# Two self attentions row-tiled, and an attention over queries with negated scores, in a twelve-stage perceiver on one core

### What does this kernel compute?

```python
# layer 1, cross: softmax over the queries (axis=1), H = 16 heads of D = 8
q = (queries @ Wq + bq).reshape(N, L, H, D)        # N = 16, L = 64
k = (keys @ Wk + bk).reshape(N, S, H, D)           # S = 128
v = (values @ Wv + bv).reshape(N, S, H, D)
sm = jnp.einsum('nlhd,nshd->nlhs', q, k) / math.sqrt(D)
sm = jax.nn.softmax(sm, axis=1)
attn = jnp.einsum('nlhs,nshd->nlhd', sm, v).reshape(N, L, H * D)
return attn @ Wo + bo

# layers 2 and 3, self: causal, 16 heads of 8, q and k rotated by position
att = jnp.einsum('bhqd,bhkd->bhqk', q, k) / scale
att = jnp.where(mask, att, -jnp.inf)
att = jax.nn.softmax(att, axis=-1)
y = jnp.einsum('bhqk,bhkd->bhqd', att, v)
```

### Which lines change?

In the attention over queries the hardware loop becomes a full layout of the batches. GpSimd makes half as many columns of masked queries, times minus the scale, so the scores come out negated and scaled and the minimum is at once the bias of the exponential. The keys are read where they stand, and two matmuls of 64 rows each (row tiles) fill a pair of banks; there are three pairs. ScalarE takes twelve heads from PSUM, without the accumulator, and four from a difference; VectorE sums all sixteen heads. GpSimd multiplies the values by the inverse sums and a head mask, so that the product, four matmuls to a column group, lands where it belongs, and ScalarE copies it out.

In the self attentions the loop is laid out in full too. The scores of a batch are two row tiles of 256 columns in two banks, with a causal addition to each; the products go round the four column groups. ScalarE's part does the same operations as before. The semaphores of `l3x` are merged with those of `l1x`, with no other change there.

Only the added lines and some of what stands around them are shown; the lines they replace are in the functions above.

```diff
+    c["head_of_eight"] = (p[:, None] // HD % 8 == np.arange(8)[None, :]) * -(float(HD) ** -0.5)
...
+OWN = 12
+xa_in = sem("xa_in")
+xa_score = sem("xa_score")
+xa_low = sem("xa_low")
+xa_less = sem("xa_less")
+xa_exp = sem("xa_exp")
+xa_inverse = sem("xa_inverse")
+xa_spread = sem("xa_spread")
+xa_val = sem("xa_val")
+xa_av = sem("xa_av")
+l1_low = small[:, 0:3, :]
+l1_less_at = big[:, 2048:2816].rearrange("p (a c) -> p a c", a=3)
+l1_values = work[:, 0:1024].rearrange("p (a c) -> p a c", a=2)
+l1_shares = work[:, 1024:1152].rearrange("p (a c) -> p a c", a=2)
+
+def l1_exps(b):
+    return (e if b % 4 < 2 else et)[:, 1024 * (b % 2):1024 * (b % 2) + 1024]
 def pool_l1x(pool):
...
     pool.wait_ge(q_ready, 2 * 1 + 2)
     pool.wait_ge(k_ready, 4 * 1 + 4)
...
+    def queries(b):
+        if b >= 2:
+            pool.wait_ge(xa_score, b - 1)
+        pool.tensor_tensor(moving[:, b % 2, 0:512].rearrange("p (h l) -> p h l", l=L),
+                           q[:, L * b:L * b + L].unsqueeze(1).to_broadcast([128, 8, L]),
+                           cst("head_of_eight").unsqueeze(2).to_broadcast([128, 8, L]), ALU.mult).then_inc(xa_in, 1)
+
+    def weighed(b):
+        s = b % 2
+        pool.wait_ge(xa_inverse, b + 1)
+        pool.tensor_tensor(l1_shares[:, s, :].rearrange("p (j h) -> p j h", j=4),
+                           small[:, 4 + s, :].unsqueeze(1).to_broadcast([128, 4, H]),
+                           cst("head_mod_four").rearrange("p (j h) -> p j h", j=4), ALU.mult).then_inc(xa_spread, 1)
+        pool.wait_ge(xa_spread, b + 1)
+        if b >= 2:
+            pool.wait_ge(xa_av, b - 1)
+        pool.tensor_tensor(l1_values[:, s, :].rearrange("p (j h d) -> p j h d", j=4, d=HD),
+                           v[:, b, :].rearrange("p (h d) -> p h d", d=HD).unsqueeze(1).to_broadcast([128, 4, H, HD]),
+                           l1_shares[:, s, :].rearrange("p (j h) -> p j h", j=4).unsqueeze(3)
+                           .to_broadcast([128, 4, H, HD]), ALU.mult).then_inc(xa_val, 1)
+
+    for b in range(B + 2):
+        if b < B:
+            queries(b)
+        if b >= 2:
+            weighed(b - 2)
 def pe_l1x(pe, stage, m):
...
     pe_project(pe, 1, stage, m)
     pe.wait_ge(v_ready, 4)
     pe.wait_ge(q_ready, 4)
...
+    def scores(b):
+        pe.wait_ge(xa_in, b + 1)
+        if b >= 3:
+            pe.wait_ge(xa_exp, b - 2)
+        for r in range(2):
+            last = mm(pe, bank(2 * (b % 3) + r), k[64 * r:64 * r + 64, S * b:S * b + S],
+                      moving[64 * r:64 * r + 64, b % 2, 0:512])
+        last.then_inc(xa_score, 1)
+
+    def weighted(b):
+        s = b % 2
+        pe.wait_ge(xa_val, b + 1)
+        if b >= 2:
+            pe.wait_ge(ha_at, b - 1)
+        for j in range(4):
...
+                h = 4 * g + j
+                last = mm(pe, bank(6 + s)[32 * g:32 * g + 32, 0:L],
+                          l1_values[:, s, 128 * j + 32 * g:128 * j + 32 * g + 32],
+                          l1_exps(b)[:, L * h:L * h + L], start=(j == 0), stop=(j == 3))
+        last.then_inc(xa_av, 1)
+
+    for b in range(B + 3):
+        if b < B:
+            scores(b)
+        if b >= 3:
+            weighted(b - 3)
     pe_out_heads(pe, stage, "l1x_wo", 0)
 def act_l1x(act, m):
...
+    def exponents(b):
+        s = b % 3
+        act.wait_ge(xa_low, b + 1)
+        if b >= 4:
+            act.wait_ge(xa_av, b - 3)
+        for h in [*range(8, H), *range(H - OWN, 8)]:
+            if h == H - OWN:
+                act.wait_ge(xa_less, b + 1)
+            act.activation(l1_exps(b)[:, L * h:L * h + L], bank(2 * s + h // 8)[:, h % 8 * L:h % 8 * L + L],
+                           ACT.Exp, bias=l1_low[:, s, h:h + 1], scale=-1.0)
+        act.activation(l1_exps(b)[:, 0:L * (H - OWN)], l1_less_at[:, s, 0:L * (H - OWN)],
+                       ACT.Exp).then_inc(xa_exp, 1)
+
+    def columns(b):
+        act.wait_ge(xa_av, b + 1)
+        act.copy(at[:, L * b:L * b + L], bank(6 + b % 2)[:, 0:L]).then_inc(ha_at, 1)
+
+    for b in range(B + 4):
+        if b >= 4:
+            columns(b - 4)
+        if b < B:
+            exponents(b)
 def dve_l1x(dve, norm):
...
+    def maxima(b):
+        s = b % 3
+        dve.wait_ge(xa_score, b + 1)
+        dve.tensor_reduce(l1_low[:, s, :], banks(2 * s, 2, L), AX.X, ALU.min).then_inc(xa_low, 1)
...
+        dve.tensor_tensor(l1_less_at[:, s, 0:L * (H - OWN)].rearrange("p (h l) -> p h l", l=L),
+                          l1_low[:, s, 0:H - OWN].unsqueeze(2).to_broadcast([128, H - OWN, L]),
+                          banks(2 * s, 1, L)[:, 0:H - OWN, :], ALU.subtract).then_inc(xa_less, 1)
+
+    def inverses(b):
+        total = small[:, 4 + b % 2, :]
+        dve.wait_ge(xa_exp, b + 1)
+        if b >= 2:
+            dve.wait_ge(xa_spread, b - 1)
+        dve.tensor_reduce(total, l1_exps(b).rearrange("p (h l) -> p h l", l=L), AX.X, ALU.add)
...
+        dve.reciprocal(total, total).then_inc(xa_inverse, 1)
+
+    for b in range(B + 2):
+        if b < B:
+            maxima(b)
+        if b >= 2:
+            inverses(b - 2)
     dve_out_heads(dve, 3)
...
+SCORES = (6, 0)
...
     pool.wait_ge(sa_rot, 4 * n - 2)
...
+    def operands(b):
+        s = b % 2
+        if b >= 2:
+            pool.wait_ge(ha_score, base("score", st) + b - 1)
+        pool.tensor_tensor(moving[:, s, 0:256].rearrange("p (i c) -> p i c", c=L),
+                           k[:, L * b:L * b + L].unsqueeze(1).to_broadcast([128, 4, L]),
+                           cst("pair_of_four").unsqueeze(2).to_broadcast([128, 4, L]), ALU.mult)
+        pool.tensor_tensor(still[:, s, 0:128].rearrange("p (j l) -> p j l", l=L),
+                           q[:, L * b:L * b + L].unsqueeze(1).to_broadcast([128, 2, L]),
+                           cst("head_parity").unsqueeze(2).to_broadcast([128, 2, L]), ALU.mult).then_inc(ha_in, 1)
+
+    for b in range(B + 2):
+        if b == 2:
             pool.wait_ge(sa_vb, n + 1)
...
+        if b == 8:
+            pool.wait_ge(sa_rot, 4 * n)
+        if b < B:
+            operands(b)
+        if b >= 2:
+            if b >= 4:
+                pool.wait_ge(ha_av, base("av", st) + b - 3)
+            make_values(pool, b - 2, b % 2, "value_soft")
 def pe_self(pe, st, m):
...
     pe.wait_ge(sa_rot, 4 * n)
...
+    def scores(b):
+        s = b % 2
+        pe.wait_ge(ha_in, base("in", st) + b + 1)
+        if b == 1:
+            pe.wait_ge(sa_vb, n + 1)
+        if b >= 2:
+            pe.wait_ge(ha_less, base("less", st) + b - 1)
+        for r in range(2):
+            mm(pe, bank(SCORES[s] + r)[:, 0:256], still[64 * r:64 * r + 64, s, 0:128],
+               moving[64 * r:64 * r + 64, s, 0:256], start=True, stop=False)
+        for r in range(2):
+            last = mm(pe, bank(SCORES[s] + r)[:, 0:256], cstb("identb"), cstb("causal")[:, 0:256],
+                      start=False, stop=True)
+        last.then_inc(ha_score, 1)
+
+    def turns(b):
+        s = b % 2
+        pe.wait_ge(ha_exp, base("exp", st) + b + 1)
+        if b >= 2:
+            pe.wait_ge(ha_et, base("et", st) + b - 1)
+        for g in range(4):
+            last = pe.transpose(bank(4 + s)[:, 128 * g:128 * g + 128], exps[:, s, 128 * g:128 * g + 128],
+                                cst("ident"))
+        last.then_inc(ha_turn, 1)
+
+    def weighted(b):
+        s = b % 2
+        pe.wait_ge(ha_et, base("et", st) + b + 1)
+        pe.wait_ge(ha_val, base("val", st) + b + 1)
+        if b >= 2:
+            pe.wait_ge(ha_at, base("at", st) + b - 1)
+        if b == 0:
+            pe.wait_ge(sa_vb, n + 1)
+        for j in range(2):
...
+                mm(pe, bank(2 + s)[32 * g:32 * g + 32, 0:64], values[:, s, 128 * j + 32 * g:128 * j + 32 * g + 32],
+                   exps_t[:, s, 128 * g + 64 * j:128 * g + 64 * j + 64], start=(j == 0), stop=(j == 1))
+        for j in range(2):
...
+                last = mm(pe, bank(2 + s)[32 * g:32 * g + 32, 64:128], cst("value_soft")[:, 32 * j:32 * j + 32],
+                          exps_t[:, s, 128 * g + 64 * j:128 * g + 64 * j + 64], start=(j == 0), stop=(j == 1))
+        last.then_inc(ha_av, 1)
+
+    for b in range(B + 3):
+        if b < B:
+            scores(b)
+        if 2 <= b < B + 2:
+            turns(b - 2)
+        if b >= 3:
+            weighted(b - 3)
     pe_out_heads(pe, st, name + "_wo", 0)
...
 def dve_self(dve, st, norm):
...
+    def maxima(b):
+        s = b % 2
+        top = small[:, s, 0:8].rearrange("p (r i) -> p r i", r=2)
+        dve.wait_ge(ha_score, base("score", st) + b + 1)
+        sc = ps[:, SCORES[s]:SCORES[s] + 2, 0:256].rearrange("p r (i c) -> p r i c", c=L)
+        dve.tensor_reduce(top, sc, AX.X, ALU.max)
+        dve.drain()
+        if b >= 2:
+            dve.wait_ge(ha_exp, base("exp", st) + b - 1)
+        dve.tensor_tensor(less[:, s, 0:512].rearrange("p (r i c) -> p r i c", r=2, c=L), sc,
+                          top.unsqueeze(3).to_broadcast([128, 2, 4, L]), ALU.subtract).then_inc(ha_less, 1)
+
```

(187 more changed lines are left out.)

13 lines of the change are left out of this document (removed).

### Where does the old version spend its time?

The page is one execution under the profiler, slowest core; times in us unless marked ns, Lnnn a source line. Parts: engine busy times, 40 slices in busy tenths (PEclk is TensorE's granted clock), DMA queues, the critical chain, the costliest instruction groups (busy, mean ns, idle before and its releaser), DMA issues.

```text
span 1144.2 us, 17443 instructions
## 1 busy us (share of the span) xinstructions
PE 831.4 (73%) x5807; PEld 536.6 (47%) x5821; DVE 661.9 (58%) x1816; ACT 334.5 (29%) x853; POOL 275.5 (24%) x357
## 2 busy tenths in 40 slices
PE   5531863664857551099638988999999897987997
PEld 2431741122424251067425665666666464763664
DVE  4562024887765757023357758777777567766444
ACT  2100422773520510032122421222223891422121
POOL 1015035440029000500324610000000763630000
PEclk9755786886889865589968989999999998988999
DMA  9021410000000020222100011111111000000110
GB/s 370 27 74 37 127 46 12 0 0 1 0 1 0 1 111 0 70 79 74 41 15 1 0 29 28 42 35 40 36 38 32 2 3 1 1 1 0 50 35 26
DMA packets 26891, 42.41 MB, mean 37 GB/s; under 512 B 3666, under 2 KB 21972, under 8 KB 26068
## 3 DMA queue, kind: packets, MB, share of 16 engines
q1 hardware_dynamic: 24788, 37.50, 10.1%
q0 software_dynamic: 2048, 4.20, 1.2%
HBM read 34.34 MB, written 7.34 MB: 36 GB/s over the span
## 4 chain that ended last, share of the span: by engine, by line
PE 60%; DVE 15%; POOL 9%; issue 5%; ACT 4%; DVEq 3%; DMA 2%; ACTq 0%; SPq 0%; another core or an unknown queue 0%; POOLq 0%
PE ps L289 54%; POOL sent L784 3%; POOL et L790 2%; PE ps L275 2%; POOL big L1509 2%; DVE stats L251 1%; PE ps L1217 1%; PE ps L1388 1%; ACT e L1107 1%; DVE e L1833 1%; DVEq L1124 1%; DVE moments L254 1%; DMA v<-sent 1%; POOL work L1512 1%; DVE small L1123 1%
## 5 line engine op out<-in xcount | busy, mean ns | idle before, releaser
L289 PE MATMUL ps<-xnt,slots 128*128 128x512 f32 x424 | 203.6, 606 | 0.9 <-DVE k L2061 0.8
L289 PEld LDWEIGHTS ps<-slots,big 128*128 128x128 f32 (+1 forms) x1168 | 150.2, 191 | 57.9 <-issue 40.2
L289 PE MATMUL ps<-slots,big 128*128 128x128 f32 (+1 forms) x1168 | 154.1, 278 | 7.3 <-DVE big L1955 4.1
L289 PE MATMUL ps<-big,work 128*128 128x512 f32 (+2 forms) x256 | 115.0, 627 | 32.0 <-POOL work L1512 12.1
L269 POOL TENSOR_TENSOR rstd<-variance,minus_half 128x4 f32<-128x4 f32 x30 | 30.7, 1023 | 386.0 <-DVE variance L256 386.0
L289 PEld LDWEIGHTS ps<-xnt,slots 128*128 128x128 f32 x424 | 74.6, 196 | 58.8 <-issue 56.2
L275 PE MATMUL ps<-cfs,xn 128*128 128x128 f32 x104 | 29.4, 437 | 97.6 <-DVE xn L261 97.6
L1768 ACT ACTIVATE work<-ps 128x512 f32<-128x512 f32 x72 | 43.0, 597 | 148.1 <-PE ps L289 148.1
L953 DVE SCALAR_TENSOR_TENSOR x<-ps,gcol,x 128x128 f32<-128x128 f32 x288 | 81.1, 344 | 6.6
L1955 DVE TENSOR_TENSOR big<-work,ps 128x512 f32<-128x512 f32 x72 | 49.5, 688 | 47.2 <-ACT work L1768 46.9
L289 PEld LDWEIGHTS ps<-big,work 128*128 128x128 f32 (+1 forms) x256 | 39.8, 202 | 66.2 <-issue 48.3
(11 more groups left out here) (318 smaller groups left out, 1465.0 us busy)
## 6 DMA issues: line engine op xcount, KB each, us to landing
slots<-in_l2f SPq DMA_DIRECT2D x36, 192.0 KB, 2.4
slots<-in_l1f SPq DMA_DIRECT2D x8, 768.0 KB, 4.6
slots<-in_l0f SPq DMA_DIRECT2D x8, 514.0 KB, 4.2
slots<-in_l3f SPq DMA_DIRECT2D x17, 192.0 KB, 2.4
v<-sent SPq DMA_DIRECT2D x8, 256.0 KB, 4.1
made<-e SPq DMA_DIRECT2D x16, 128.0 KB, 1.8
sent<-slots SPq DMA_DIRECT2D x1, 1280.0 KB
cfs<-in_cf SPq DMA_DIRECT2D x1, 1169.5 KB, 7.9
```

The lines of the kernel that those rows point to most:

```text
L289: return pe.matmul(o, lhs, rhs, start=start, stop=stop)
```

### How fast was the old version?

| | |
|---|---|
| median of three runs | 1141.97 us |
| the profiled execution's own time | 1146.02 us |
| its span | 1144.2 us |
| TensorE busy | 831.4 us (73%) |
| VectorE busy | 661.9 us (58%) |
| ScalarE busy | 334.5 us (29%) |
| GpSimd busy | 275.5 us (24%) |
| mean granted clock of TensorE | 0.849 |
| chain that ended last, by engine | PE 60%, DVE 15%, POOL 9%, issue 5%, ACT 4% |

### Did it help?

New time over old: 1.0062, so slower.

The changed kernel takes 1150.67 us (median of six runs, 1149.36 to 1154.54) against 1143.18 us before: a ratio of 1.0062, 95% interval 1.0044 to 1.0081. It is slower by 7.5 us.

What follows compares the result with a forecast made beforehand. It took TensorE to bind the self attentions, VectorE after the change, and nothing to be saturated in the attention over queries. Gains of 13 and 18 us summed to 31 us, so 1111 us, range 1098 to 1128.

Steps and rivals of the forecast that it cites:

- 13 us from the two self attentions: Both self-attention loops: 0.4 us a batch saved, times 16 batches, times 2 loops, is 13 us.
- 18 us from the attention over queries: Attention over queries: 1.1 us a batch saved, times 16 batches, is 18 us.
- with three pairs of score banks they overlap, so about 3.5 us a batch: Attention over queries: VectorE at 3.4 us with drains and ScalarE at 3.4 us overlap, giving about 3.5 us a batch.
- 3.1 us of operations: Attention over queries, VectorE: 1.22 us reduction, one as long for sums, subtraction about 0.4, reciprocal 0.25; 3.4 with drains.
- The clock: Self attentions: TensorE loses clock 1.00; at half clock 3.6 us a batch, 18 us more, ending at 1146; no own chance stated.
- forecast at 1.8 us: Self attentions, TensorE: half the layer-3 cross loop's 3.11 us, 1.56, plus causal addition of about 0.2, makes 1.8 us a batch.
- 0.4 us of drains and waits: Self attentions: VectorE binds with 2.17 us of operations, with drains and waits about 2.6 us a batch.
- and not 0.4: Self attentions: the forecast gain of 0.4 us a batch, from 3.03 us before to about 2.6 us.
- 3.5 against 4.6 us a batch: Attention over queries: a batch falls from 4.6 us once it runs to about 3.5 us, a gain of 1.1 us.

### Why was the prediction wrong?

The forecast was 1111 us, 31 us faster: 13 us from the two self attentions and 18 us from the attention over queries. The kernel came out 7.5 us slower, 1150.67 us against 1143.18.

**The main cause of the measured outcome** is the order of work on GpSimd and VectorE in the attention over queries, which closes a ring that spans one single batch. GpSimd prepares the queries of batch b+1 only behind the values of batch b-2. Those values need the sums of b-2, and VectorE takes these only behind the minimum of batch b. That minimum needs the scores of b, and these need the queries of b. So 1.04 us of queries, 2.08 of scores, 1.22 of minimum, 0.42 of difference, 1.21 of sums, 0.25 of reciprocal, 0.29 of shares and 1.07 of values, 7.58 us, follow one another, and with the gaps between engines a batch takes 7.90 us where it took 4.77 before (the mean distance of the maxima of two batches). With GpSimd's values moved back by one batch, and nothing else, the turn stayed at 7.89 us but held two batches, and the kernel took 1097.92 us: 52.8 us less. With the old attention over queries beside the new self attentions it took 1119.96 us, so the new one costs 30.7 us as it stands. VectorE's first operation of the sixteen batches, the maximum before and the minimum after, then the minimum with GpSimd's values moved back (shortest, median and longest in ns, then the first and the last start):

```profile
L1123 DVE TENSOR_REDUCE small<-ps x16: 1210/1224/1226, 195.0 to 266.6; 128x16 f32<-128x1024 f32 x16
```

```profile
L1177 DVE TENSOR_REDUCE small<-ps x16: 1215/1224/1225, 193.2 to 299.3; 128x16 f32<-128x1024 f32 x16
```

```profile
L1177 DVE TENSOR_REDUCE small<-ps x16: 1161/1225/1225, 190.5 to 244.4; 128x16 f32<-128x1024 f32 x16
```

Thirteen turns of 7.90 in place of 4.77 us would cost 40.7 us. The first three minima start only 1.7 us apart, before the ring closes, which gives back 6.2 us, and the first one starts 8.8 us into its stage where it was 12.0, which gives back 3.2 more; the 31.3 us that remain are near the 31.0 by which the stage became longer.

**The step that failed** is "with three pairs of score banks they overlap, so about 3.5 us a batch". In the changed kernel a batch took 7.90 us. The step took the busiest engine's work for the batch time, as if enough buffers made the engines independent. The work itself was judged well: VectorE was given 3.1 us of operations and has 1.22 + 0.42 + 1.21 + 0.25 = 3.10. But the buffers were not what limited it; the slack between two in-order queues was, and the diff shows it without any measurement: GpSimd and VectorE both lag by two batches. Nothing in the forecast weighed that order, not even as a rival. In the trace the queries of the next batch, which need nothing from the values, start only when those end (at 240.75 us, where the values ran from 239.72 for 1.07). The Trainium skill's page "PSUM — Partial Sum Buffer" (section Engine vs sequencer instructions) says that the queues of ScalarE, VectorE and GpSimd are strict FIFO, and this agrees. A gap of 4.71 us stood before the minimum of every settled batch on VectorE; with the other order and the same buffers these gaps came to 7.9 us in 48 us, some two thirds of a microsecond a batch. The Trainium skill's page "Perfetto Trace Analysis" (section Optimization Strategy) says that a gap which repeats on the engine that should be saturated can mean too few buffers for the next tile; here it meant the order.

**The clock** was the strongest rival of the forecast, in the self attentions: there TensorE, idle a quarter of each batch, was to fall from clock 1.00. The condition did not come about. Its work on a batch, forecast at 1.8 us, came to 1.97 us (from the transposes at 663.86 us to those at 665.83), and VectorE's batch to 2.12 and not 2.6, so that TensorE was busy 23.31 of 25 us from 660 us on, at clock 1.00:

```profile
650.00:655.00 5.00, 3.98 (x16) 2.27 (x17) 3.46 (x6) 2.48 (x4) 3.60 (x7) 0.51 0.00 0
660.00:685.00 25.00, 23.31 (x529) 16.38 (x527) 22.79 (x48) 13.45 (x25) 17.99 (x32) 1.00 0.01 3
```

Only the start of the first loop ran low, at 0.51 from 650 to 655 us, near the level of 1.2 GHz, with 2.6 us a batch; the second loop was at 1.00 (985 to 1018 us). Why the start ran low was not tried. In the attention over queries the clock did fall, from 0.84 to 0.57, but that is not the origin of the loss: with matmuls added until the clock was 1.00 a batch still took 6.95 us. The low clock adds 0.95 us to each batch of the ring. That the ring alone brought it down is not shown: with GpSimd's values moved back it was still 0.64.

**The self attentions** were right in mechanism and mis-sized. VectorE did become the limit once the loop ran, by a small margin (2.12 us a batch against TensorE's 1.97), but a batch takes 2.12 us and not 2.6: the forecast added 0.4 us of drains and waits to 2.17 us of operations. The timeline of VectorE in the changed kernel shows next to none of that:

```profile
663.41 0.69 DVE L1539 TENSOR_TENSOR big<-ps,small 128x512 f32<-128x512 f32 x1
664.02 0.55 DVE L1545 RECIPROCAL work<-ps 128x64 f32<-128x64 f32 x1
664.64 0.23 DVE L1547 TENSOR_TENSOR at<-ps,work 128x64 f32<-128x64 f32 x1
664.78 0.68 DVE L1535 TENSOR_REDUCE small<-ps 128x8 f32<-128x512 f32 x1
665.54 0.69 DVE L1539 TENSOR_TENSOR big<-ps,small 128x512 f32<-128x512 f32 x1
```

Where an operation doesn't need the one before it, it starts before that ends (664.02 against 663.41 + 0.69; 664.78 against 664.64 + 0.23), which pays for the gaps of 0.07 and 0.08 us where it does (before 664.64 and before 665.54). So a settled batch gives 0.91 us and not 0.4. Sixteen of them would be 14.6 us a loop; the two stages gave 11.9 and 13.7 us by the traces of the kernel before and after, and both together 23.4 us in the run with the old attention over queries.

What the new attention over queries is worth without the ring of one batch: 1119.96 - 1097.92 = 22.0 us, near the 18 us forecast, but in part by luck. The forecast set 3.5 against 4.6 us a batch, of which the second was a little low; once it runs, the repaired loop takes 3.95 us, which the ring, now of two batches, still sets, and 3.59 on average with the first batches, against 4.77. Of the 22 us some 3 come from the earlier first minimum. VectorE is busy only 36.52 of 48 us there; a lag of still more batches was not tried.

### What carries over to other kernels?

Before summing busy times, write down for every engine the order in which it takes the steps of a batch, and follow each wait back through those orders: if the way returns to the same step a batch earlier, the batch time cannot be less than the sum of that way, whatever the engines' loads and however many buffers there are; if it spans two batches, half the sum is the bound. Where two engines wait on each other in both directions, try lags that differ: here one number in one engine's loop was worth 52.8 us, more than the 22.0 us that the saved work was worth. In this trace the sign was that every engine was idle more than half the time, and that the waits named each other in a circle.

### What did the runs show of the hardware?

In the attention over queries, with TensorE busy for 24.72 of 63.20 us, the mean granted clock was 0.57 and the two row-tiled score matmuls took 2.08 us. With unread matmuls added in the gaps TensorE was busy for 56.64 of 63.20 us, the clock was 1.00 (2.4 GHz) and the same pair took 1.13 us.

In the self attentions the products and sums of one batch, the same number of matmuls into the same four column groups, took from 646.58 to 647.90 us before, group by group, and from 664.38 to 664.97 us after, going round the groups: 1.32 and 0.59 us, from the first of them to the next matmul behind them, both at clock 1.00. That the loop was a hardware loop before is not the reason: the last batches, which stood laid out behind that loop, took the same 1.32 us (661.75 to 663.07). The transposes were as long as before, 0.60 us.
